# Constant matmuls at three waits of a drain, and filler row numbers read four at a time

## The edit

Constant matmuls are put before three places of TensorE's program: eight before the contexts of the last batch, five before the expert products issued in the slot just after the last count, seven before the transposes of tile 20 (the first of the last phase). The fillers' row numbers are read by SyncE in two multi-loads of four.

```diff
-            def first_rows(n, count):
+            def loaded_rows(table, i, count):
 
                 return nc.values_load_multi_w_load_instructions(
-                    row_tab[0:1, n:n + count], engines=[mybir.EngineType.SP], min_val=0, max_val=FILL)[1]
+                    table[0:1, i:i + count], engines=[mybir.EngineType.SP], min_val=0, max_val=FILL)[1]
...
                     sp.wait_ge(pads_ready, 1)
-                    for e in range(X):
-                        end = sp.value_load(pad_tab[0:1, e:e + 1], min_val=0, max_val=FILL)
-                        sp.dma_start(rows[bass.ds(end, P), :], filler[:, :]).then_inc(pads_stored, 16)
+                    for e in range(0, X, GROUP):
+                        for end in loaded_rows(pad_tab, e, GROUP):
+                            sp.dma_start(rows[bass.ds(end, P), :], filler[:, :]).then_inc(pads_stored, 16)
...
-            def keep_warm(count):
+            def keep_warm(count, into):
                 for _ in range(count):
-                    pe.matmul(bank[2][:, :], ones[:, :], ones[:, None, :].to_broadcast([P, 4, P]),
+                    pe.matmul(into, ones[:, :], ones[:, None, :].to_broadcast([P, into.shape[1] // P, P]),
                               start=True, stop=True)
...
                 for t in ctxs.get(S, ()):
+                    if t == NT - BATCH:
+                        pe.wait_ge(eT_saved, NT)
+                        keep_warm(8, bank[2][:, :])
                     contexts(t)
...
+                    if n == PHASE_FIRST[-1]:
+                        keep_warm(7, bank[5][:, :])
                     expert_transposes(n)
                 for n in tiles_c.get(S - 2, ()):
+                    if S - 16 == group_slot(CUT_GROUP[-1]):
+                        pe.wait_ge(x1T_saved, PAIRS)
+                        keep_warm(5, bank[5][:, :])
                     if starts_word(n):
                         word = load_experts(pe, n)
                     expert_products(n, word)
```

More of the change, by code:

```diff
@@ L419, in _ @@
                     if n % GROUP == 0:
-                        start = first_rows(n, GROUP)
+                        start = loaded_rows(row_tab, n, GROUP)
                     if n == first_n:
@@ L1121, in _ @@
             pe.wait_ge(ones_ready, 1)
-            keep_warm(9)
+            keep_warm(9, bank[2][:, :])
             fold(0, wk_loaded)
```

## The program it belongs to

```python
q = softmax((x @ Wq.T + bq) @ Wfq.T + bfq);  k = softmax((x @ Wk.T + bk) @ Wfk.T + bfk)
v = x @ Wv.T + bv
scores = einsum('bhsd,bhtd->bhst', q, k)
x = layernorm(x + (scores / scores.sum(-1)) @ v)
idx = argmax(x @ sign(tile_sigs).T)          # one expert of 8 for each token
x = layernorm(x + x @ W[idx] + b[idx])
```

## Where the time went without the edit

| what | us |
|---|---|
| median of three runs (lowest, highest) | 228.36 (226.78, 229.34) |
| the profiled execution, its span | 227.29, 225.6 |
| busy: TensorE, VectorE, ScalarE, GpSimd | 187.6, 154.2, 125.2, 102.2 |
| spacing of two issues of token loads in SyncE's queue (at 164.88 and 165.41) | 0.53 |
| last scatter instruction into the expert-ordered buffer starts | 172.06 |
| last output scatter instruction starts | 218.40 |

### One profiled run, no edit

One profiled execution on the slowest core, in us unless ns is written; L12 is line 12 of the kernel. 1 busy time (PEld: TensorE's weight loads), 2 busy tenths in 40 slices (PEclk: granted clock), 3 DMA queues, 4 the chain that ended last, 5 costly groups with the idle time before them and its releaser, 6 DMA issues.

```text
span 225.6 us, 4528 instructions
## 1 busy us (share of the span) xinstructions
PE 187.6 (83%) x1068; PEld 157.1 (70%) x1068; DVE 154.2 (68%) x647; ACT 125.2 (56%) x353; POOL 102.2 (45%) x133
## 2 busy tenths in 40 slices
PE   6589999999998999999999589986986699993000
PEld 2467888888896888899898589775865478882000
DVE  0457666688889889789887885999885527776000
ACT  2016657457673775865786444455643447887200
POOL 6001331222354324765717143436677635777760
PEclk9999999999999999999999957999697969999555
DMA  4961449500630501613301172115666675732210
GB/s 123 353 224 48 142 129 349 174 0 3 247 128 3 186 0 46 242 55 97 135 1 51 54 199 84 51 49 168 180 195 249 190 214 147 220 122 74 87 42 0
DMA packets 21225, 28.56 MB, mean 127 GB/s; under 512 B 3117, under 2 KB 16942, under 8 KB 21072
## 3 DMA queue, kind: packets, MB, share of 16 engines
q1 hardware_dynamic: 17168, 19.34, 27.3%
q0 software_dynamic: 3456, 8.66, 10.5%
q10 hardware_dynamic: 576, 0.26, 0.6%
HBM read 18.52 MB, written 10.65 MB: 129 GB/s over the span
## 4 chain that ended last, share of the span: by engine, by line
PE 59%; DVE 11%; issue 8%; DMA 6%; SPq 5%; POOL 4%; ACT 3%; DVEq 1%; POOLq 1%; ACTq 0%
PE bank L990 20%; PE bank L1006 13%; PE pair_banks L1040 6%; POOL out L504 4%; PE bank L1117 4%; PE bank L1065 4%; DMA xT_sb<-in_xT 3%; PE bank L1030 3%; PE bank L1050 3%; PE pair_banks L1117 2%; PE bank L1017 2%; SPq L415 2%; DVE ctxn L717 2%; DMA xs<-routed_rows 1%; SPq L416 1%
## 5 line engine op out<-in xcount | busy, mean ns | idle before, releaser
L990 PE MATMUL bank<-wkq,xTs 128*128 128x512 f32 (+1 forms) x198 | 52.3, 400 | 2.5 <-DVE wkq L643 1.5
L504 POOL DMA_INDIRECT out<-o_sb,xs_id x39 | 37.9, 972 | 22.6 <-ACT o_sb L599 15.2
L495 POOL DMA_INDIRECT routed_rows<-x,row_of x32 | 32.6, 1020 | 20.7 <-DVE row_of L779 12.6
L488 POOL TENSOR_TENSOR esum<-esum,ekn 128x256 f32<-128x256 f32 x24 | 20.1, 837 | 48.2 <-ACT ekn L539 48.2
L1117 PE MATMUL bank<-w_sb,xsT 128*128 x128 | 37.2, 418 | 4.7 <-DVE yc L868 2.7
L990 PEld LDWEIGHTS bank<-wkq,xTs 128*128 128x128 f32 x198 | 34.1, 189 | 8.8 <-DVE wkq L643 1.9
L567 ACT ACTIVATE ek<-neg_s,neg_max 128x256 f32<-128x256 f32 x32 | 16.3, 509 | 41.5 <-DVE neg_max L679 41.5
L1006 PE MATMUL bank<-ekn,x_sb 128*128 128x256 f32 x128 | 32.6, 380 | 0.5 <-ACT ekn L539 0.3
L1117 PEld LDWEIGHTS bank<-w_sb,xsT 128*128 128x128 f32 x128 | 23.9, 208 | 8.9 <-issue 6.7
L1006 PEld LDWEIGHTS bank<-ekn,x_sb 128*128 128x128 f32 x128 | 23.8, 189 | 5.4 <-issue 1.2
L1040 PE MATMUL pair_banks<-kvd,eT_sb 128*128 128x136 f32 x128 | 21.6, 294 | 3.7 <-DVE ctxn L717 2.8
(11 more groups left out here) (124 smaller groups left out, 318.9 us busy)
## 6 DMA issues: line engine op xcount, KB each, us to landing
xs<-routed_rows SPq DMA_DIRECT2D x39, 132.0 KB, 2.3
xT_sb<-in_xT SPq DMA_DIRECT2D x8, 512.0 KB, 4.5
x_sb<-in_x SPq DMA_DIRECT2D x8, 512.0 KB, 5.0
w_sb<-in_W SPq DMA_DIRECT2D x2, 1024.0 KB, 9.1
routed_rows<-filler SPq DMA_DIRECT2D x8, 132.0 KB
bias_sb<-in_b SPq DMA_DIRECT2D x1, 1024.0 KB, 7.1
out<-o_sb,xs_id POOLq DMA_INDIRECT x39, 2.5
routed_rows<-x,row_of POOLq DMA_INDIRECT x32, 2.6
```

Of the source, the lines that this page charges most:

```text
L488: pool.tensor_tensor(esum[:, b % 2, :], first_in, ekn[:, t % E_RING, :], ALU.add).then_inc(esum_ready, 1)
L495: pool.indirect_dma_start(out=rows, out_offset=bass.IndirectOffsetOnAxis(ap=row_of[:, t:t + 1], axis=0), in_=x1[:, t, :], in_offset=None, ...
L504: pool.indirect_dma_start(out=out, out_offset=bass.IndirectOffsetOnAxis(ap=xs_id[:, n:n + 1], axis=0), in_=o_sb[:, n % Y_RING, :], in_offs ...
L990: last = pe.matmul(proj_ps[t % 2][:, part, :], xTs[:, t % XT_RING, xi, c, :], wkq[:, wi, c, part, :], start=(xi + wi + c == 0), stop=((xi, ...
```

## Expected

The drain was taken as bound by SyncE's filler stores and token loads, TensorE's wait and lower clock at tile 20, and GpSimd's closing scatters. 1.8 + 1.0 - 1.0 + 2.4, about 4 us, gave 224.4 us (222.2 to 227.4).

## Timing with the edit

New time over old: 0.9897, so faster.

The kernel with the change takes 225.31 us (median of four runs, 224.31 to 225.81) against 228.00 us before, also of four runs; the ratio is 0.9897, 95% interval 0.9852 to 0.9941. Ratios leave out slow runs, those more than 1.5% above a kernel's fastest, which the medians contain, and the profiles of the two kernels with constants but without the new loads are of slow runs. The profiled execution took 224.31 us; its span is 222.6 us, against 225.6 before.

The account below looks back on a forecast made before the run.

Parts of the forecast that it names:

- the terms of +1.0 and -1.0: In the drain: 1.0 us gained from a higher clock after 130 us, 1.0 us lost to fillers that outlast the wait.
- The loads, forecast 1.8 us: SyncE's queue in the drain: row numbers four by one load make the last phase's token loads start 1.8 us earlier.
- The clock behind tile 20, forecast 2.4 us for the seven constants: TensorE, 180.13 to 186 us: the seven constants before tile 20 return about 2.4 us of half-clock time.
- The first eight constants, forecast 1.0 us: Wait before 130.05 us: eight constants fit its 2.54 us; higher clock afterwards brings the drain about 1 us forward.
- The constants that outlast the wait, forecast a loss of 1.0 us: Before tile 20: the seven cost about 1.7 us of a shortened wait; fillers outlasting it lose 1.0 us.
- The strongest other way: Constants run at 0.42 us, outlast the first wait, delay tile 20, gain no clock: 230 us; chance of slower 0.07.

## Review

### Why the prediction was right, and where its sum was not

The forecast was 224.4 us (222.2 to 227.4), faster by over 1% with a chance of 0.72. The kernel took 225.31 us against 228.00, ratio 0.9897 (0.9852 to 0.9941). Time and direction were right, though the interval reaches past 0.99, so that "over 1%" is not clear of noise. Of the four terms of the sum one was right, two came to nothing in the first profile and one was too large; that the terms of +1.0 and -1.0 cancelled was luck.

**Main cause.** The end of the kernel is set by the moment at which GpSimd's 24 closing output scatters begin to run back to back, as a closing train: 32.41 us behind the first output scatter in place of 35.84. Two things bring them forward. SyncE issues the last phase's token loads earlier, 22.61 us behind the first output scatter in place of 24.72, since two multi-loads replace eight single reads between the filler stores; so TensorE starts tile 20, the first of that phase, 2.0 us earlier. And from tile 20 to the train it takes 7.43 us in place of 8.90, with a granted clock of 1.00 where the kernel before had 0.50 from 182 to 184. The loads bring both: with the loads alone, and not one constant matmul added, the kernel took 225.33 us (ratio 0.9913, 0.9853 to 0.9972), the drain from the first output scatter to the last was 61.05 us in place of 65.21, and the granted clock was 1.00 from 178 us on. The constants bring the second only: with the seven alone tile 20 started as late as before (27.11 us behind the first output scatter in place of 26.94), and the drain took 63.57 us. In the time of the kernel the two can't be told apart (the seven alone gave 0.9915); that the loads have the larger share is read from one profile of each.

**The loads, forecast 1.8 us:** right in mechanism and size, though not as it was added up. The forecast's own prices, 1.82 us for four row numbers and 0.53 us for a store, give 7.9 us for the eight stores and a gain of 1.4 us, not the 7.5 and 1.8 that it wrote. Measured, the eight stores with their reads took 7.1 us in place of 9.2. The token loads came 2.1 us earlier and tile 20 came 2.0 us earlier (24.98 in place of 26.94 us behind the first output scatter). It isn't more since the landing of the last filler store, 2.18 us after its issue, has become the release. The Trainium skill, "DMA: Bandwidth & Descriptors", section on latency and other measured facts, gives a `tensor_load` a floor of about 600 ns and says that the compiler unrolls it four times to amortize it. The trace doesn't agree with the floor: the eight single reads were loads of 0.27 to 0.44 us each, and a multi-load was one load of 0.30 or 0.56 us for all four row numbers.

**The clock behind tile 20, forecast 2.4 us for the seven constants:** the stretch at half clock went, but the size was too large, and the gain does not need the seven. From tile 20 to the closing train it took 7.43 us in place of 8.90, so 1.47. With the seven alone the same stretch took 7.10 us; with the loads alone it took 6.85. Either part is enough for it, so together they gain it once. With all the constants and no new loads the gain in time was not clear of noise (ratio 0.9967, 0.9916 to 1.0018); the seven by themselves gave 0.9915 (0.9863 to 0.9966). The reason behind the term, that the clock falls because TensorE waits and is held when the wait is filled, is not shown. With all constants and no new loads a wait of 2.41 us was left before tile 20, with the seven alone one of 2.34 us, both longer than the 1.90 us before, and the clock did not fall. With the loads alone there was no such wait because TensorE came late, after a stretch at 0.50 from 174 to 177. And the fall at 182 us is on record in one profile, that of the kernel before.

**The first eight constants, forecast 1.0 us:** not borne out. The step was that a higher clock after 130 us brings the drain forward. TensorE's scores ahead of the eight began at 125.53 in place of 125.12, and the first output scatter was at 153.63 in place of 153.19: 28.10 us between them in place of 28.07, so nothing was gained there. The lower clock came all the same, at 135 to 139 us, after two more waits of 0.79 and 1.63 us for VectorE. Against other kernels the eight may yet gain something: the four others without them took 28.9 to 29.3 us over this stretch, a second profile of the whole change 27.95, but the kernel with all constants and the old reads 29.58. In time, leaving the eight out cost nothing: the rest of the change gave 0.9828 (0.9759 to 0.9898).

**The constants that outlast the wait, forecast a loss of 1.0 us:** nothing in the first profile of the change, where the constants ended at 178.5 and the rows landed at 178.57; 1.51 us in a second profile of the same kernel, where TensorE came late from the phase before and the rows were already there. This cost depends on which of the two is late in an execution.

**The strongest other way** was that the constants run at 0.42 us each, as the nine at the start do. They took 0.24 us each (7 in 1.67), as forecast from a projection matmul at the higher clock. The Trainium skill, "TensorE: Matmul & The Clock Gate", Part 1, gives 426.7 and 215.7 ns for 512 columns at 1.2 and 2.4 GHz. The traces agree: 3.78 / 9 = 0.42 us at the start, and 1.51 / 7 = 0.216 us in the chain of the second profile.

In sum: 2.0 (tile 20) + 1.5 (clock) = 3.4 us behind the first output scatter with rounding, less the 0.44 us by which that scatter came later, is the 3.0 us between the two spans.

Two things stay open. Whether constants add anything to the loads is not settled: ratios with both run from 0.9828 to 0.9897, the loads alone gave 0.9913, and the intervals overlap, while in the profiles the drain with both (61.78 to 62.47 us) is no shorter than with the loads alone (61.05). And why the clock falls at one wait and not at another is not known. Near 172 us, behind the place of the five constants, TensorE waits for VectorE in all eight profiles: the clock fell behind waits of 2.74, 2.60, 2.09 and 2.04 us and stayed at 1.00 behind waits of 2.75, 2.60, 1.87 and 1.86 us. The five stood ahead of two of the falls and of two of the others. So neither the length of the wait nor the five decide it there, and the five were not tried by themselves.

### What to carry to other kernels

When an engine's clock falls behind a wait, look first for what ends the wait: here the earlier loads gave the wait's time and came with the higher clock, where constant work came with the higher clock alone. One profile does not show what the clock follows from: two executions of the same kernel had the lower clock at different places. Two measures against the same lost stretch gain it once, so their worth is measured one at a time. Filler work ahead of a tile costs nothing only while the tile's data is later than the engine; once the loads are early, the filler can be on the path (1.51 us in one execution here).

### What the runs showed of the hardware that was not expected

The granted clock is shown as 1.00 in the first 4 us of the kernel before, where nine constants of 512 columns took 0.42 us each, the pace of the lower level. At the very start the row of the clock does not tell the pace; the durations do.

The stretch of lower clock around 130 to 140 us lay at 131 to 137 before, at 135 to 139 and 134 to 137 in two profiles of the same changed kernel, at 139 to 146 with all constants but the old loads, and at about 130 to 140 in the four other kernels without the eight constants. The Trainium skill, the same Part 1, says that the default is the lower clock and that "activity releases the throttle", and its table of states has two levels. The stretches agree with two levels: 0.50 and 1.00, and values between only where a stretch of 2 us holds a change. A wait of 2.34 or 2.41 us behind seven constants left the clock at 1.00, and one of 1.90 us without them was followed by 0.50.
